# First attention: projection chunks right behind the turning, values of two key tiles in every second step

## The edit

The chunk is now issued right behind the turning, ahead of the values. The values of the unit before are no longer issued one key tile a step: the even steps of a unit issue none, the odd steps issue two key tiles in a row. What is computed, the buffers and the semaphores stay.

```diff
         if s + 2 < STEPS0:
             scores(s + 2)
         turn(s)
-        if u:
-            values(u - 1, j)
         c = s % (BATCH * KTILES)
         if pair + 1 < PAIRS0 and c < CHUNKS0:
             make(pair + 1, c)
+        if u and j % 2:
+            values(u - 1, j - 1)
+            values(u - 1, j)
     for j in range(KTILES):
         values(STEPS0 // KTILES - 1, j)
```

## The program it belongs to

```python
def _L0_attn_ref(X, Wq, Wk, Wv, Wpost):
    Q = (X @ Wq).reshape(n, s, 16, 64)
    K = (X @ Wk).reshape(n, s, 16, 64)
    V = (X @ Wv).reshape(n, s, 16, 64)
    raw_attn = jnp.einsum('bshe,bthe->bsth', Q, K * inv_sqrt_d)
    attn = jax.nn.softmax(raw_attn, axis=2)
    A = jnp.einsum('bsth,bthe->bshe', attn, V).reshape(n, s, 1024)
    A = jax.nn.gelu(A, approximate=False)
    return X + A @ Wpost
...
x = x + _L0_attn_ref(_layernorm(x, axis=-1), L0_attn_Wq, L0_attn_Wk, L0_attn_Wv, L0_attn_Wpost)
```

## Baseline

| | |
|---|---|
| median of 3 runs | 3977.2 us (3977.18 to 3981.12) |
| profiled execution, its time | 3964.85 us |
| its span | 3963.1 us |
| TensorE matmul busy | 2992.2 us, 76% of the span |
| VectorE busy | 2177.1 us, 55% |
| ScalarE busy | 1534.2 us, 39% |
| TensorE busy, 360 to 420 us | 60.00 of 60.00 us, granted clock 1.00 |
| VectorE busy, 360 to 420 us | 42.50 us |
| ScalarE busy, 360 to 420 us | 38.86 us |
| matmuls of scores (L633) | 144.6 us busy |
| transposes of the turning (L645) | 139.8 us |
| matmuls of values (L658) | 137.5 us |
| matmuls of chunks (L615, L619) | 71.2 and 36.2 us |
| VectorE's wait for scores (L763 for L633) | 125.9 us |

### Its profile

The page is one execution under the profiler, slowest core; times in us unless marked ns, Lnnn a source line. Parts: engine busy times, 40 slices in busy tenths (PEclk is TensorE's granted clock), DMA queues, the critical chain, the costliest instruction groups (busy, mean ns, idle before and its releaser), DMA issues.

```text
span 3963.1 us, 55003 instructions
## 1 busy us (share of the span) xinstructions
PE 2992.2 (76%) x18784; PEld 1859.4 (47%) x18784; DVE 2177.1 (55%) x5972; ACT 1534.2 (39%) x3837; POOL 267.2 (7%) x416
## 2 busy tenths in 40 slices
PE   4699999557677669997777776473529379899699
PEld 4344445535545544444554554472429234444344
DVE  1376765257558555776746755237424355566545
ACT  2466665235535533554454552121102112255322
POOL 2100000110000000000000000311030300011000
PEclk7899999688989988998899998686759689899699
DMA  4200000430100100001010011451027134000044
GB/s 153 84 1 1 1 1 1 133 90 6 31 27 3 34 17 1 1 1 35 10 27 27 9 28 56 135 164 57 5 86 210 45 78 115 21 1 1 4 103 111
DMA packets 98564, 189.48 MB, mean 48 GB/s; under 512 B 14976, under 2 KB 61184, under 8 KB 93696
## 3 DMA queue, kind: packets, MB, share of 16 engines
q1 hardware_dynamic: 89824, 168.76, 15.4%
q0 software_dynamic: 7424, 16.86, 1.4%
q10 hardware_dynamic: 1056, 0.52, 0.0%
HBM read 148.53 MB, written 20.53 MB: 43 GB/s over the span
## 4 chain that ended last, share of the span: by engine, by line
PE 60%; DVE 21%; issue 4%; POOL 4%; DMA 4%; ACT 3%; DVEq 2%; SPq 0%; POOLq 0%; ACTq 0%
PE ps L1588 6%; PE ps L936 5%; PE ps L2160 3%; PE ps L633 3%; PE ps L645 3%; PE ps L950 3%; PE ps L1331 3%; PE ps L658 3%; PE ps L964 3%; PE ps L1599 3%; DVE arena L2428 3%; POOL slots_in L333 2%; POOL arena L339 2%; PE ps L2228 2%; DVE arena L2438 2%
## 5 line engine op out<-in xcount | busy, mean ns | idle before, releaser
L950 PE MATMUL ps<-arena 32*128 32x512 f32 (+3 forms) x1024 | 328.4, 582 | 10.4 <-ACT arena L1068 10.1
L936 PE MATMUL ps<-arena 32*128 32x512 f32 (+3 forms) x1024 | 327.6, 594 | 10.0 <-DVE arena L1119 4.9
L1068 ACT ACTIVATE arena<-ps 128x512 f32<-128x512 f32 (+3 forms) x384 | 199.0, 549 | 275.0 <-DVE ps L1155 138.2
L2428 DVE CUSTOM_DVE_ANT_0 arena<-ps,arena 128x128 f32<-128x128 f32 x512 | 118.5, 287 | 264.0 <-PE ps L2160 263.3
L1588 PE MATMUL ps<-xT,arena 128*128 128x512 f32 x544 | 255.4, 593 | 1.4 <-ACT arena L233 1.4
L2301 ACT ACTIVATE arena<-arena 128x128 f32<-128x128 f32 x512 | 198.3, 389 | 148.5 <-DVE arena L2428 148.2
L763 DVE TENSOR_REDUCE arena<-ps 128x2 f32<-128x1024 f32 x128 | 156.8, 1225 | 126.2 <-PE ps L633 125.9
L2135 PE MATMUL ps<-ident,arena 128*128 128x128 f32 x1024 | 146.6, 303 | 88.6 <-DVE arena L2412 87.3
L2169 PE MATMUL ps<-ident,arena 128*128 128x128 f32 x512 | 86.7, 294 | 164.6 <-DVE arena L2438 164.6
L2135 PEld LDWEIGHTS ps<-ident,arena 128*128 128x128 f32 x1024 | 133.9, 211 | 134.6 <-DVE arena L2412 134.2
L936 PEld LDWEIGHTS ps<-arena 32*128 32x128 f32 x1024 | 146.0, 197 | 106.1 <-DVE arena L1122 61.3
(11 more groups left out here) (302 smaller groups left out, 6324.5 us busy)
## 6 DMA issues: line engine op xcount, KB each, us to landing
arena<-in_l_w SPq DMA_DIRECT2D x80, 512.0 KB, 4.4
arena<-gates_dram SPq DMA_DIRECT2D x64, 512.0 KB, 6.5
arena<-in_l_w SPq DMA_DIRECT2D x48, 514.0 KB, 4.5
arena<-arena SPq DMA_DIRECT2D x128, 128.0 KB, 2.3
arena<-slots_in SPq DMA_DIRECT2D x32, 256.0 KB, 3.0
arena<-in_l_w SPq DMA_DIRECT2D x34, 192.0 KB, 2.4
slots_out<-arena SPq DMA_DIRECT2D x20, 260.0 KB, 5.5
slots_in<-arena POOLq DMA_DIRECT2D x16, 256.0 KB, 7.3
```

The lines of the kernel that those rows point to most:

```text
L936: pe.matmul(k.ps[:, MAX_BANKS[mm % len(MAX_BANKS)], 0:cols], b["q"][group(j), g, bt * SEQ + t * P:bt * SEQ + (t + 1) * P], b["k"][group(j) ...
L950: o = pe.matmul(k.ps[:, bank, first:SEQ], b["k"][group(j), g, bt * SEQ + t * P:bt * SEQ + (t + 1) * P], b["q2"][group(j), it % 2, first:SE ...
L1068: a.activation(to[:, first:SEQ], k.ps[:, bank, first:SEQ], ACT.Exp).then_inc(k.sem("fa_exp"), 1)
L2428: o = v.tensor_tensor_reduce(b["s"][:, u % 2, c, :], k.ps[:, u % 2, c * P:(c + 1) * P], b["mask"][:, min(u % (SEQ // WINDOW), 1), :], -1.0 ...
```

## Expected

The prediction took TensorE, always busy in the first attention, to set the pace. Its terms, -16 - 8 + 11 + 3 = -10 us, led to a forecast of 3967 us, range 3958 to 3977.

## Measured

The edit hardly moved the run time (-0.3%).

The changed kernel takes 3969.4 us in the median of 22 runs (3953.6 to 3978.3), the kernel before, timed in as many, 3979.0 us (3969.8 to 3994.2). The ratio is 0.997, 95% interval 0.996 to 0.998: about 12 us less, between 8 and 16.

What follows compares the result with a forecast made beforehand.

Steps and rivals of the forecast that it cites:

- The gain of the chunk's place: First attention, 80 of 84 chunk steps: a chunk costs 0.86 us behind a turning, 1.06 behind values; 16 us less.
- The gain of two calls of values in a row: First attention, values: two calls in a row save about 0.13 us; 62 pairs give 8 us less.
- The standstill in the 22 pairs of steps without a chunk: First attention, even to odd step: TensorE waits 0.5 us for VectorE's division; 22 pairs cost 11 us.
- The further 3 us: Estimated loss of 3 us for ScalarE's work at the head of a chunkless unit and for the last step's values.
- The rival: Chunkless pairs: gaps of 1 us instead of 0.5 cancel the gain; chances 0.25 within 0.2%, 0.07 slower.

## Review

### Why the time came out as forecast, and where the sum was off

The main cause: TensorE sets the pace of this attention, 60.00 of the 60.00 us from 360 to 420 us busy before, and a group of matmuls is dearer when the array is used in another shape than by the group before. A chunk (the projections of 512 tokens) costs 0.86 us right behind the turning (the eight transposes of the probabilities), both using the whole 128x128 array, and 1.06 behind values (probabilities times V), which use it as two halves of 64 columns. With the chunk moved alone, the attention's 128 steps, from the first turning to the output projection, went from 488.2 to 472.6 us, 15.6 less; 80 chunks changed place, and 80 x 0.20 = 16. With the chunk between scores and turning it is the turning that got cheap, 0.87 us instead of 1.02, and the chunk was dear again: it matters that two groups of one shape stand together, not which of them is first.

The Trainium skill, "TensorEngine Tiling (Array Packing)", section Tiling Modes, says: "Changing tiling mode (not just tile) drains the TensorE". The traces agree in the cost of the changes that could be compared: 0.20 us for a chunk behind values or scores, 0.15 for a turning behind scores and for values behind a chunk or a turning. They show the cost and not what the array does in that time.

Point by point:

- The gain of the chunk's place, forecast at 16 us from the first four steps of the kernel before, where no values stood between: right, 15.6 us.
- The gain of two calls of values in a row, forecast at 0.13 us for each of 62 pairs, 8 us: undersized. I had set a run of four calls that follows a wait (3.67 us, counted from its first start to its last end) against 4 x 1.01, what calls add in a full queue. Counted as the run was, two calls last 1.94 us, and 1.94 + 2 x 0.86 = 3.66: each further call saved 0.15 there too. A pair costs 1.87 us against 2.02, so 0.15, 9.3 us in all.
- The standstill in the 22 pairs of steps without a chunk, forecast at 0.5 us each: right in kind. Turning and scores take TensorE 2.08 us from the start of the even turning, while the copy and the division that the odd one waits for are through only 2.6 us after that start. Such a pair lasts 6.58 us instead of 6.18, and since pairing saves 0.15 in it, the standstill and its after-effects cost about 0.55. With the pairs given up in just these steps the 128 steps took 466.5 us instead of 474.9.
- The further 3 us that I estimated for ScalarE at the head of a chunkless unit and for the last step: this term failed most. ScalarE's delay is real, the scores stand 0.44 us there, but it takes the place of the turning's wait in that pair and does not come on top: the first pair of a unit lasts 6.58 us in six of seven units (6.93 in one), the second 6.59. The last step lost 0.3 us (11.76 us from the start of the last turning to the output projection before, 12.02 after). With the one longer pair that is some 0.6 us instead of 3.
- The rival, standstills of 1 us a pair through late copies, maxima and exponentials: it did not come. A pair loses 0.40 us net (0.75 in one of the 22), and the even turning behind it starts without a wait every time.

The sum was -10 us; the 128 steps gave -13.3 us. By steps: 40 pairs with a chunk, 8.29 to 8.36 us before and about 0.55 less now, give -22 us, the chunkless pairs 22 x 0.40 = +9. The program's ratio, 0.997 (0.996 to 0.998), stands for 8 to 16 us and holds both numbers. The direction was forecast for the right reason: the saving of the chunk's place was read where the new order already stood in the old trace, and it is the largest term. That 3967 us lies within 3 us of the measured 3969.4 is in part luck: the savings were 1.3 us too small and the extra 3 us some 2.4 us too much, and single runs of either kernel spread over some 25 us.

The pairing was no gain on top of the chunk's place. Made alone it took the 128 steps from 488.2 to 482.7 us, 5.5 less, but only because it also puts the chunks of the even steps right behind the turning: 40 x 0.20 = 8. With the chunk moved alone the steps took 472.6 us, with both parts 474.9: 62 pairs save 9.3 us and the standstills take more than that back. With pairs only where a chunk covers the wait they took 466.5 us, and the program 3957.7 us, ratio 0.9943 (0.9919 to 0.9967).

### What to carry to other kernels

Where TensorE is busy all the time, order its groups so that those that use the array in the same shape (whole, row halves, column halves) stand together, and look for places in the old trace where the new neighbours already meet: their cost there is the forecast. But work taken out from between two dependent groups is also their cover: compute the other engines' path between them (here 2.6 us from one turning's start to the next one's input) and keep at least that much work in the gap, step by step, not on average. A reordering that gains in one kind of step and stalls in another should be made in the first kind alone.

### What the hardware showed that I had not expected

The extra cost of a group behind another shape has a size of its own, and it is close to one weight load of that group: 0.20 us for chunks, whose loads take 0.19, 0.15 for turnings and values, whose loads take 0.14. I had expected 0.20 for the turning too.

Loads do run beside matmuls on the same rows: the eight loads of a turning take 8 x 0.141 = 1.13 us by their own durations, while the whole turning takes 0.87 behind a chunk; and a chunk's first load started 0.27 us before the matmuls of the turning ahead of it ended, 399.10 against 399.37. The Trainium skill, "TensorE: Matmul & The Clock Gate", section Part 3: Packing small matmuls — row/col tiling, says that a weight load overlaps running matmuls only when its row group differs. These rows say otherwise for full-array groups, and the measurement decides.

The stage's gain of 13.3 us was invisible in the spans of single profiled executions, 3963.1 before and 3964.8 after: unchanged stages moved by 15 us between them.
